# Self-attention, its norms and the tree's decision done per chunk, inside the stages on either side

## What was changed

Self-attention, the norm ahead of it, the norm behind it and the tree's decision now run per chunk. Chunk 0's norm and attention are spread over the steps 4 to 15 of xattn1's loop, with bank 5 lent out between two uses; the start of chunk 1 follows in its last steps. The rest of chunk 1 and all of chunks 2 and 3 are put at fixed places inside the groups of the dense stage: `later` says which step of which chunk stands at which of the four places of a group, and every engine calls `later_chunks` at those places. Chunk 0's decision comes first after the loop. SyncE writes and spreads the rows of a chunk when its turn comes. Both barriers and the calls of keep_busy there are gone; the per-chunk attention has small buffers of its own (q0, k0, v0, sc0, pd0, pdT0), sel moves to another place, and GpSimd's share of one norm goes to VectorE. Helpers of the same names exist per engine; the diff is cut to the core.

```diff
...
+        norms = [(4, 0), (4, 1), (5, 0), (5, 1), (4, 2), (5, 2), (4, 3), (5, 3)]
+
+        def rows_done(k, c):
+
+            return 4 * CH + 3 + norms.index((k, c))
+
+        later = [{}, {0: "exp", 1: "weights", 4: "outputs", 5: "norm5", 6: "rows5", 7: "nodes", 8: "paths"}]
+        for s0 in (8, 19):
+            later.append({s0 + n: step for n, step in enumerate(
+                ("moments", "norm4", "rows4", "project", "scores", "exp", "weights", "outputs", "norm5", "rows5", "nodes",
+                 "paths"))})
+        fillers = {6: "rows", 7: "queries", 8: "keys", 9: "scores", 10: "values", 13: "weights", 14: "outputs"}
...
-            rows_out(1)
-
-            sp.wait_ge(leaf_out[0], 16)
-            spread(0)
-            spread(1)
-            rows_out(2)
-            rows_out(3)
-            for n in range(2):
-
-                sp.wait_ge(leaf_out[n], 16 * CH // 2)
-            for g2 in range(2, 3 * CH):
-
-                sp.wait_ge(S_("lf_m"), 2 * (g2 - 1))
+            sp.wait_ge(S_("x1_km"), 2 * T)
+            for g2 in range(3 * CH):
+                c = g2 // 3
+                if g2 % 3 == 0:
+                    if c:
+                        rows_out(c)
+
+                    sp.wait_ge(leaf_out[c % 2], 16 * (c // 2 + 1))
+                if g2 >= 2:
+                    sp.wait_ge(S_("lf_m"), 2 * (g2 - 1))
                 spread(g2)
...
+            def rows_turned(k, c, b):
+
+                n = norms.index((k, c))
+                for m in range(CT):
+                    pe.wait_ge(S_("ln_xn"), tiles_before(4, 0) + CT * n + m + 1)
+                    tr = pe.transpose(ps(b)[:, P * m:P * m + P], xn[:, n % 2, m, :], ident[:])
+                tr.then_inc(S_("ln_tr"), 1)
+
...
+            def own_project(c, w, b):
+
+                pe.wait_ge(ld["wqkv"], 16)
+                pe.wait_ge(S_("ln_ev"), rows_done(4, c))
+                pe.matmul(ps(b), wqkv[:, D * w:D * w + D], xnT[:, CW * c:CW * c + CW], start=True,
+                          stop=True).then_inc(S_("sa_q"), 1)
+
+            def own_products(c, b):
+
+                pe.wait_ge(S_("sa_qk"), 2 * c + 2)
+                for n in range(2 * CT):
+                    t, u = divmod(n, 2)
+                    mm = pe.matmul(ps(b)[64 * u:64 * u + 64, S * t:S * t + S], q0[:, S * n:S * n + S],
+                                   k0[:, S * n:S * n + S], start=True, stop=True)
+                mm.then_inc(S_("at_sc"), 1)
+
...
+            def own_outputs(c, b):
+
+                pe.wait_ge(S_("at_ptev"), c + 1)
+                pe.wait_ge(S_("sa_vev"), c + 1)
+                for t in range(CT):
+                    mm = pe.matmul(ps(b)[:, P * t:P * t + P], pdT0[:, t, :], v0[:, t, :], start=True, stop=True)
+                mm.then_inc(S_("at_y"), 1)
+
+            def nodes(c, b):
+
+                pe.wait_ge(ld["tree"], 16 * 23)
+                pe.wait_ge(S_("ln_ev"), rows_done(5, c))
+                pe.matmul(ps(b)[0:96, :], nw[:], xnT[:, CW * c:CW * c + CW], start=True, stop=True).then_inc(S_("tr_sc"), 1)
+
+            def paths(c, b):
+
+                pe.wait_ge(S_("tr_path"), 2)
+                pe.wait_ge(S_("tr_dec"), c + 1)
+                pe.matmul(ps(b)[0:96, :], pathb[:], decb[c % 2][:], start=True, stop=True).then_inc(S_("tr_z"), 1)
+
...
+            def free_first(t):
+
+                step = fillers.get(t)
+                if step == "rows":
+                    pe.wait_ge(S_("ln_ev"), rows_done(4, 0))
+                elif step == "queries":
+                    pe.wait_ge(S_("sa_qk"), 1)
...
+                    free_first(t)
...
                     project_values(t + 1)
+                    if t == T:
+                        own_project(1, 0, 0)
+                        own_project(1, 1, 1)
...
+                    first_chunk(t)
...
-            keep_busy(5, 4)
-            end_phase(pe, 2)
-
-            keep_busy(5, 8)
+            own_values(1, 2)
+            own_products(1, 3)
...
-            norm_transposes(4)
-            pe.wait_ge(S_("ln_ev"), 5 * CH + 2)
-            pe.wait_ge(ld["wqkv"], 16)
-            for c in range(CH):
-                for w in range(2):
...
-            keep_busy(6, 6)
-            attend(0)
-            keep_busy(5, 8)
-            end_phase(pe, 2)
-
-            keep_busy(5, 10)
-            norm_transposes(5)
-            pe.wait_ge(S_("ln_ev"), 6 * CH + 2)
...
+            rows_turned(5, 0, 6)
+            pe.wait_ge(S_("x1_add"), T)
+            nodes(0, 7)
+
+            def later_chunks(s):
+
+                for c in range(1, CH):
+                    step = later[c].get(s)
+                    if step == "rows4":
+                        pe.wait_ge(S_("tr_sel"), c)
+                        rows_turned(4, c, 6)
+                    elif step == "project":
+                        own_project(c, 0, 6)
+                        own_project(c, 1, 7)
+                    elif step == "scores":
+                        pe.wait_ge(S_("sa_qk"), 2 * c + 2)
+                        own_values(c, 6)
+                        own_products(c, 7)
+                    elif step == "weights":
+                        pe.wait_ge(S_("sa_vev"), c + 1)
+                        if c == 1:
+                            pe.wait_ge(S_("tr_sel"), 1)
+                        own_weights(c, 6)
+                    elif step == "outputs":
+                        own_outputs(c, 7)
+                    elif step == "rows5":
+                        rows_turned(5, c, 6)
+                    elif step == "nodes":
+                        nodes(c, 7)
+                    elif step == "paths":
+                        paths(c, 6)
...
-                if g2 == 0:
-                    pe.wait_ge(S_("tr_sel"), CH)
+                if g2 % 3 == 0:
+                    pe.wait_ge(S_("tr_sel"), c + 1)
...
                     for k in range(NB):
+                        if k == NB // 2:
+                            later_chunks(s)
...
-            for c in range(CH):
-                hidden(0, (2 * c, 2 * c + 1))
-                paths(c)
-            for g2 in range(3 * CH + 1):
-                if 0 < g2 < 3 * CH:
-                    hidden(g2)
-                if g2 == 1:
-                    pe.wait_ge(S_("tr_sel"), CH)
-                    keep_busy(6, 24)
+            hidden(0, range(2))
+            paths(0, 6)
+            pe.wait_ge(S_("sa_vev"), 2)
+            pe.wait_ge(S_("at_own"), 2)
+            hidden(0, range(2, 4))
+            later_chunks(0)
+            hidden(0, range(4, NB))
+            later_chunks(1)
+            for g2 in range(1, 3 * CH + 1):
+                if g2 < 3 * CH:
+                    hidden(g2, range(4))
+                    later_chunks(4 * g2)
+                    hidden(g2, range(4, NB))
+                    later_chunks(4 * g2 + 1)
                 if g2 == 3 * CH:
 
                     pe.wait_ge(S_("lf_oev"), 3 * CH - 1)
                     pe.wait_ge(S_("lf_h"), NB * 3 * CH)
                     own_scores(0)
                     own_scores(1)
-                if g2:
-                    leaves_out(g2 - 1)
+                leaves_out(g2 - 1, 4 * g2 + 2)
+                later_chunks(4 * g2 + 3)
             pe.wait_ge(S_("lf_oev"), 3 * CH)
...
+            def late_rows(k, c):
+
+                n = norms.index((k, c))
+                newton(11 + n, chunk_tiles(c))
+                dve.wait_ge(S_("ln_r"), 12 + n)
+                dve.wait_ge(S_("ln_ev"), 4 * CH + 1 + n)
+                for m in range(CT):
+                    t = CT * c + m
+                    dve.tensor_scalar(xn[:, n % 2, m, :], x[:, t, :], mean[:, t:t + 1], rstd[:, t:t + 1],
+                                      ALU.subtract, ALU.mult).then_inc(S_("ln_xn"), 1)
...
+            def own_masked(c, b):
+
+                own = ps(b)[:, 0:CT * S].rearrange("p (t s) -> p t s", s=S)
+                dve.wait_ge(S_("at_sc"), c + 1)
+                if c == 0:
+                    dve.wait_ge(S_("keep"), 2)
+                dve.tensor_tensor(sc0, own, keep[:, None, :].broadcast_to([P, CT, S]), ALU.mult).then_inc(S_("at_own"), 1)
+                dve.wait_ge(S_("at_own"), c + 1)
+                chain(dve.tensor_scalar(eqz0, sc0, 0.0, MASK_NEG / D_SCALE, ALU.is_equal, ALU.mult))
+
+            def own_lowered():
+
+                chain(dve.tensor_tensor(sc0, sc0, eqz0, ALU.add))
+
+            def own_maximum(c):
+
+                chain(dve.tensor_reduce(amx[:, chunk_tiles(c)], sc0, AX.X, ALU.max))
+
+            def own_less(c):
+
+                dve.tensor_tensor(sc0, sc0, amx[:, chunk_tiles(c), None].broadcast_to([P, CT, S]),
+                                  ALU.subtract).then_inc(S_("at_sub"), 1)
+
+            def own_probabilities(c):
+
+                h = chunk_tiles(c)
+                dve.wait_ge(S_("at_exp"), c + 1)
+                chain(dve.tensor_reduce(asm[:, h], sc0, AX.X, ALU.add))
+                chain(dve.reciprocal(ars[:, h], asm[:, h]))
```

(230 more changed lines are left out.)

110 lines of the change are left out of this document (37 added, 73 removed).

## What the kernel has to compute

```python
x = x + _L1_xattn_ref(_layernorm(x), ctx_768, mask, ...)      # 16 heads
x = x + _L1_attn_ref(_layernorm(x), L1_attn_W)                # own rows, below
x = x + _L1_ffn_ref(_layernorm(x), ...)                       # three trees of leaves, then attention over their rows

def _L1_attn_ref(x, W):
    ...
    q, k, v = jnp.split(qkv, 3, axis=-1)
    scores = jnp.einsum('bqd,bkd->bqk', q, k) / jnp.sqrt(d_k)
    scores = jnp.triu(scores, k=0)
    scores = jnp.where(scores == 0, MASK_NEG, scores)
    attn = jax.nn.softmax(scores, axis=-1)
    return jnp.einsum('bqk,bkd->bqd', attn, v)

def _fff(x, node_w, node_b, w1, b1, w2, b2):                  # once for q, k and v
    for _ in range(DEPTH):                                    # 4 levels, 16 leaves of 64
        score = xf . node_w[cur] + node_b[cur]
        cur = 2 * cur + 1 + (score >= 0)
    sel = one_hot(cur - N_NODES, N_LEAVES)
    hidden = relu(xf @ w1[l] + b1[l]) * sel                   # every leaf is computed
    return hidden @ w2 + sel @ b2
```

## Baseline

| | before |
|---|---|
| median of 3 runs | 814.6 us |
| profiled execution, its own time | 816.22 us |
| its span | 814.5 us |
| TensorE busy | 742.9 us (91%) |
| VectorE busy | 527.8 us (65%) |
| ScalarE busy | 423.1 us (52%) |
| GpSimd busy | 315.1 us (39%) |
| mean granted TensorE clock | 0.96 |
| TensorE in 559 to 636 us: products of norms, attention and tree decision (L1032, L587, L1057, L1019, L1042, L1001, L1011, L1062) | 38.3 us |

### Its profile

One profiled execution on the slowest core, in us unless ns is written; L12 is line 12 of the kernel. 1 busy time (PEld: TensorE's weight loads), 2 busy tenths in 40 slices (PEclk: granted clock), 3 DMA queues, 4 the chain that ended last, 5 costly groups with the idle time before them and its releaser, 6 DMA issues.

```text
span 814.5 us, 17395 instructions
## 1 busy us (share of the span) xinstructions
PE 742.9 (91%) x6646; PEld 462.2 (57%) x6651; DVE 527.8 (65%) x1009; ACT 423.1 (52%) x1454; POOL 315.1 (39%) x240
## 2 busy tenths in 40 slices
PE   8889999999887788988996899997889899999997
PEld 6678787878663233334373566664554354454646
DVE  5766957877748999997566877776462532423425
ACT  2545547464654867781203799994425223424321
POOL 1356513222223979894721588885010000000000
PEclk9999999999998989999896899999889999999999
DMA  7302530330000000000000000000005535434201
GB/s 194 89 19 56 128 101 8 99 104 14 2 2 26 1 0 1 1 0 27 0 1 1 1 3 3 3 2 12 1 1 94 127 68 68 77 65 91 52 0 52
DMA packets 24460, 32.49 MB, mean 40 GB/s; under 512 B 3514, under 2 KB 18650, under 8 KB 24218
## 3 DMA queue, kind: packets, MB, share of 16 engines
q1 hardware_dynamic: 24378, 31.39, 16.9%
HBM read 29.94 MB, written 1.44 MB: 39 GB/s over the span
## 4 chain that ended last, share of the span: by engine, by line
PE 35%; DVE 10%; POOL 7%; ACT 5%; issue 4%; DMA 1%; PEldq 0%; DVEq 0%; SPq 0%; ACTq 0%; POOLq 0%; PEld 0%
PE bank L1071 9%; PE bank L1088 7%; POOL pool L483 5%; PE bank L1096 4%; DVE pool L1451 3%; POOL pool L475 2%; PE bank L976 2%; ACT pool L1777 2%; ACT bank L1811 2%; DMA pool<-leaf_rows 1%; PE bank L958 1%; PE bank L1032 1%; DVE xn L1178 1%; PE bank L587 1%; PE bank L797 1%
## 5 line engine op out<-in xcount | busy, mean ns | idle before, releaser
L1918 ACT ACTIVATE pool<-bank,b 128x512 f32<-128x512 f32 x96 | 66.0, 688 | 112.4 <-PE bank L1071 112.4
L465 POOL TENSOR_TENSOR pool<-pool,rs 128x1024 f32<-128x1024 f32 x32 | 60.7, 1897 | 139.0 <-DVE rs L1271 139.0
L1777 ACT ACTIVATE pool<-bank,nmx 128x128 f32<-128x128 f32 x256 | 90.1, 415 | 10.3 <-DVE nmx L1366 9.3
L1720 ACT ACTIVATE pool<-bank,nmx 128x128 f32<-128x128 f32 x256 | 90.0, 422 | 0.1
L516 POOL TENSOR_TENSOR pool<-pool 128x512 f32<-128x512 f32 x64 | 81.5, 1305 | 16.9 <-ACT pool L1821 16.8
L1071 PE MATMUL bank<-xnT,w 128*128 128x512 f32 x192 | 84.9, 592 | 0.0
L483 POOL TENSOR_TENSOR pool<-pool,rs 128x1024 f32<-128x1024 f32 x32 | 60.6, 1896 | 54.3 <-DVE rs L1392 53.9
L1451 DVE TENSOR_TENSOR_SCAN pool<-bank,pool 128x512 f32<-128x512 f32 x64 | 76.3, 1210 | 2.3 <-issue 1.6
L567 POOL MEMSET pool<- 128x2048 f32 x1 | 1.8, 1805 | 186.8 <-PE bank L1088 186.8
L1720 ACT ACTIVATION_READ_ACCUMULATOR pool<-bank,nmx 128x1 f32 x256 | 67.2, 262 | 0.0
L921 PE MATMUL bank<-pool,ident 128*128 128x512 f32 x128 | 67.0, 609 | 0.0
(11 more groups left out here) (206 smaller groups left out, 1456.9 us busy)
## 6 DMA issues: line engine op xcount, KB each, us to landing
pool<-in_ctxT SPq DMA_DIRECT2D x32, 192.0 KB, 4.2
pool<-leaf_rows SPq DMA_DIRECT2D x12, 512.0 KB, 9.8
bselb<-leaf_rows SPq DMA_DIRECT2D x12, 512.0 KB, 10.5
cx<-in_ctx SPq DMA_DIRECT2D x8, 192.0 KB, 2.8
ctxT<-in_ctxT SPq DMA_DIRECT2D x1, 1536.0 KB, 9.5
x_sb<-in_x SPq DMA_DIRECT2D x4, 256.0 KB, 10.1
w<-in_q_w SPq DMA_DIRECT2D x2, 512.0 KB, 4.0
w<-in_k_w SPq DMA_DIRECT2D x2, 512.0 KB, 4.3
```

Of the source, the lines that this page charges most:

```text
L465: g.tensor_tensor(own, own, rs[:, t % 2, 8 * half:8 * half + 8, None].broadcast_to([P, 8, KEYS]), ALU.mult).then_inc(S_("xa_norm"), 1)
L1720: ex = act.activation(prob[t % 2][:, h, :], ps(g)[:, P * j:P * j + P], ACT.Exp, bias=nmx[:, h:h + 1], accum_out=sm[:, t % 2, h:h + 1])
L1777: ex = act.activation(prob1[t % 2][:, h, :], ps(g)[:, P * m:P * m + P], ACT.Exp, bias=nmx1[:, h:h + 1], accum_out=sm1[:, t % 2, h:h + 1])
L1918: act.activation(hT[g2 % 2][:, k, :], ps(n % 4), ACT.Relu, bias=b1[:, w, k:k + 1]).then_inc(S_("lf_h"), 1)
```

## Measured

Change in run time: +1.3%.

The changed kernel takes 823.25 us (median of 11 runs, 820.24 to 830.85) against 812.49 us for the kernel before (median of 11 runs): a ratio of 1.0134, 95% interval 1.0104 to 1.0164. It is slower by 1.3%, where 799 us were forecast.

A forecast was written before the change was run, and what follows sets the result against it. TensorE was taken to set the pace on both sides of the change. From 814.6 us, less 49.6 for the serial stretch, plus 8 for chunk 0, 20 for chunks 1 to 3 and 6 for waits: 799 us, range 788 to 814.

The forecast's parts named there:

- The serial stretch between the cross attention and the dense stage: From the cross attention's last projection to the leaves' second layer: 74.6 us becomes about 25 us, so 49.6 us go.
- The attention and decision of chunks 1 to 3: Dense stage: 8 us a chunk at full clock, less 4 us of chunk 1 fitting in the stretch, adds 20 us.
- waits 6 us: Waits where TensorE meets a step that VectorE has not finished: 6 us added.
- The strongest rival that was named: Each of some 25 inserted steps makes TensorE wait 1.5 us: 37 us, not 6, giving 830 us; no own chance given.
- Chunk 0's steps: Cross attention's loop: about 6 us of TensorE and 4 us of ScalarE, say 8 us with waits for bank 5.

## Review

### Why the prediction was wrong

The forecast was 799 us, 788 to 814; measured were 823 us. Step by step:

- *The serial stretch between the cross attention and the dense stage shrinks from 74.6 to 25 us.* Right: 25.0 us.
- *The attention and decision of chunks 1 to 3 add 20 us to the dense stage, and waits 6 us.* It grew by 15.4 us in place of 26, and the inserted products waited for nothing: TensorE is busy 172.65 of 173 us there. The strongest rival that was named, 1.5 us of waiting at each inserted step of the dense stage, didn't happen. That its 830 us lie nearer to the 823 us than the forecast does is chance, since the waits came in another stage.
- *Chunk 0's steps lengthen the cross attention's loop by 8 us.* This is the step that failed. The loop went from 94.4 to 139.6 us, by 45.2 us, which is 37 us more than forecast; the dense stage, 10.6 us below its forecast, gave part of that back. The 8 us were made up of TensorE's work (6 us), ScalarE's (4 us) and a little for waits. VectorE's inserted work, at its place in a queue that the other two wait on, got no price.

The main cause of the measured outcome is that VectorE, which works in order, got chunk 0's operations ahead of readings that TensorE and ScalarE wait for in every step of the loop. TensorE's waits for VectorE in the loop went from 0.4 to 20.6 us, its mean clock from 1.00 to 0.84, and its busy time grew by 27.2 us. With the inserted work taken out of the loop and done behind it, the loop took 95.9 us and the kernel 812.7 us, level with the one before. Within the loop two causes were shown.

First, VectorE's small operations are held up by GpSimd. In the kernel before, GpSimd is busy 76 of the 94.4 us with products of 1.9 us and 1.0 us between buffers in SBUF, the memory that holds the kernel's tiles. VectorE's own work in the loop reads mostly PSUM, the memory that the matrix products are written to. The change gave it short operations whose two inputs lie in SBUF, and such an operation lasts until GpSimd's ends: 1.48 us for the first one of a norm's moments, on 4 elements a partition, 1.85 us for an addition of 256 elements a partition. With the GpSimd operations made narrow they took 0.17 and 0.41 us, VectorE's busy time in the loop fell by 11.4 us, and the loop took 118.7 us in place of 139.6. The loop of the kernel without the change gained 2.1 us by the same edit, so 18.8 us of the 45.2 are this. By the Trainium skill, page "SBUF — State Buffer", section "Who interferes with whom", a VectorE instruction with two SBUF inputs contends with a GpSimd instruction that reads SBUF, the ports they share are an exclusive lock, and issue order decides who blocks. The trace agrees: the operation of 1.48 us began 0.44 us behind GpSimd's product and ended at 493.34 us, where that product ended at 493.32 us. An operation with a single input in SBUF was held up too: a multiplication and an addition with constants on 4 elements a partition, in the Newton step that refines the norm's reciprocal square root (L1285), lasted 0.97 us and ended at 506.99 us, where the GpSimd products ended at 506.97 us. Of that form, tensor_scalar, the same section of the Trainium skill says that it can contend in its 2-port modes.

The kernel before shows the same in the first steps of its loop, where it has a norm's moments, and the forecast had not looked there. From its timeline:

```profile
447.06 1.89 POOL L483 TENSOR_TENSOR pool<-pool,rs 128x1024 f32<-128x1024 f32 x1 [1.28 <-DVE rs L1392]
447.20 1.78 DVE L1151 SCALAR_TENSOR_TENSOR lnv<-lnv 128x4 f32<-128x4 f32 x1
```

Behind the loop, where GpSimd's products are over, the same operation takes 0.18 us on four times as many elements. The forecast gave these operations no price at all.

Second, the order of VectorE's queue. Bank 5 of PSUM is lent to chunk 0's step between two products with the values, and TensorE can go on only when VectorE has read it; VectorE's reading stood behind two maxima and two copies of its step. With the reading put first, nothing else changed, the loop took 121.9 us, 17.7 us less, and the kernel 810.7 us; TensorE's waits for bank 5 fell from 13.8 to 3.4 us. A step with such a hand-over took 9.11 us before that and 7.42 us after it.

The two don't add up: with both removed the loop took 108.8 us, 30.8 us less and not 38.6. All these savings are differences of single profiled executions, and that of the changed kernel was its slowest. Taken by the median times, each set against the kernel before, the order of the reading is worth some 15.5 us of the kernel. What is left against the unchanged kernel with narrow GpSimd operations, 16.5 us, holds 8.7 us of inserted products on TensorE, where 6 us had been forecast; the rest is open.

TensorE's clock goes with both. In the loop before, TensorE was busy 89.95 of 94.42 us at the full 2.4 GHz. In the changed kernel the step in which it first stood still for 2.76 us and the one behind it have a clock of 0.85 and 0.70, that is, part of them at 1.2 GHz: eight products of the scores took 1.92 us behind that standstill and 1.03 us ahead of it. With the same number of products, TensorE was busy 117.12 us at a mean clock of 0.84 in the changed kernel and 102.16 us at 0.95 with both causes removed, so 15 us of its busy time go with the clock. How much of the loop's length that is was not tried by itself.

### What to carry to other kernels

An engine with idle time has no room for one more operation if its queue is in order and the saturated engine waits on what stands behind it: ask for each inserted operation what it is put in front of, and put the release of a shared bank ahead of work that has time (here that order alone made the changed kernel 0.6% faster than the one before, and not 1.3% slower). Take the price of an operation from a stretch with the same neighbours: beside GpSimd's 1.9 us products an operation of 0.16 us lasted up to 1.8 us. In a stage that is bound by one engine's own work (here the dense stage, +15.4 us for the later chunks) the inserted steps cost their own work and no waits; in a loop with TensorE and ScalarE both nearly full and VectorE in between, they cost 45.2 us for some 9 us of products.

### What the runs showed of the hardware that was not expected

A VectorE operation on 4 elements a partition lasted 1.48 to 1.78 us while GpSimd worked on 1024, and ended within 0.1 us of it; with GpSimd's operation narrow, 0.17 us. VectorE's maxima and copies out of PSUM kept their 0.68 us at the same time. In a loop that had kept TensorE nearly always busy, its standstill of 2.76 us was followed by products at about twice their duration, from 498.2 to 507.7 us.
